# Sinkhorn's row and token sums as small fp32 products on TensorE between the experts' products, and the experts' outputs mixed from token-major tiles

## The edit

- Rows and tokens: each half of the plan (128 tokens x 16 tiles x 8 experts) is kept also turned, and the two sums of an iteration become fp32 products: two with the turned halves for the sums of the tokens (`pe_rows`), two with the plan for the tile-by-tile cross sums (`pe_cross`), and one that adds the tiles of an expert (`pe_fold`). VectorE is left with reciprocals and small masks. Two iterations run ahead of step 3, the rest one a step, with a step without one after each span.
- The guarded iteration's maximum over partitions is made by a transpose, a reduction and a product instead of GpSimd's reduction.
- `narrow` takes the product tiles as weights, so that its result has tokens on partitions; the transposes fall away, and VectorE mixes experts 0 to 6 in steps 26 to 32 and the last from the bank.
- End part: all four up products and their gelu move from the chosen experts into the stage before, and warm-up products (`keep_running`) are added or moved in the front, in latent attention and ahead of the zero count.

```diff
-MIX_STEP = 23
-UP_EARLY = 2
-FIRST_STEP, PACE = 0, (1, 1)
+UP_EARLY = FC
+PER_HALF = P // E0
+HALVES = NT // PER_HALF
...
+                p.keep_running(bank[VALUES], 4 if b < LAST else 14)
...
+                p.keep_running(bank[VALUES], 3)
...
+                    p.keep_running(bank[OWN_TURN], 6)
...
+        self.step_of = [i if i < self.AHEAD else i + 1 + sum(n < i for n in self.span_end) for i in range(self.iterations)]
+        self.at = {n: i for i, n in enumerate(self.step_of)}
+        self.ends_at = {self.step_of[i]: span for i, span in self.span_end.items()}
+        self.started = lambda i: sum(n <= i for n in self.span_start)
+        self.ended = lambda i: sum(n < i for n in self.span_end)
 
...
+        dve.wait_ge(S["cols_turned"], 1)
+        c.link(v.tensor_reduce(self.peak[:, :], self.cols_turned, AX, ALU.max))
+        v.tensor_scalar(self.peaks[:, :], self.p.ident[0:E0, 0:E0], self.peak[:, 0:1], 1.0 / SHARE, ALU.mult, ALU.mult).then_inc(S["peaks_spread"], 1)
+        dve.wait_ge(S["col_maxed"], 1)
...
+        if span < len(self.SPANS):
+            act.wait_ge(S["turned"], span + 1)
+            a(self.turned[:].rearrange("p h t -> p (h t)"), self.blocks, ACT.Copy).then_inc(S["placed"], 1)
...
-    def pool_maxima(self, pool):
-        for i in range(self.GUARDED):
-            pool.wait_ge(self.S["col_peaked"], i + 1)
-            self.nc.gpsimd.partition_all_reduce(self.col_max[:, :], self.col[:, :], P, RMAX).then_inc(self.S["col_maxed"], 1)
-
...
-    def dve_sums(self, c, i):
-
-        v, S, dve, scaled, plan = self.nc.vector, self.S, c.eng, self.scaled, self.e
+    def pe_turn(self, pe, span):
+
+        pe.wait_ge(self.S["opened"], span + 1)
+        for h in range(HALVES):
+            last = self.nc.tensor.transpose(self.blocks[:, h * P:(h + 1) * P], self.half(h), self.p.ident[:, :])
+        last.then_inc(self.S["turned"], 1)
+
+    def pe_rows(self, pe, i):
+
+        S = self.S
+        pe.wait_ge(S["placed"], self.started(i))
+        pe.wait_ge(S["cols_scaled"], i - self.ended(i))
+        for h in range(HALVES):
+            last = self.nc.tensor.matmul(self.rows[:, h * PER_HALF:(h + 1) * PER_HALF], self.turned[:, h, :], self.col_scale[:, :], start=True, stop=True)
+        last.then_inc(S["rows_summed"], 1)
+
+    def pe_cross(self, pe, i):
+
+        S = self.S
+        pe.wait_ge(S["placed"], self.started(i))
+        pe.wait_ge(S["rows_scaled"], i + 1)
+        for h in range(HALVES):
+            last = self.nc.tensor.matmul(self.cross, self.half(h), self.row_scale[:, h * PER_HALF:(h + 1) * PER_HALF], start=(h == 0), stop=(h == HALVES - 1))
+        last.then_inc(S["crossed"], 1)
+
+    def pe_fold(self, pe, i):
+
+        S = self.S
+        pe.wait_ge(S["gathered"], i + 1)
+        if i in self.span_end:
+            self.nc.tensor.matmul(self.total, self.p.share[:, :], self.spread[:, :], start=True, stop=True).then_inc(S["totaled"], 1)
+        else:
+            self.nc.tensor.matmul(self.sum, self.p.same_expert[:, :], self.part[:, :], start=True, stop=True).then_inc(S["folded"], 1)
+
+    def dve_rows(self, c, i):
+
+        v, S = self.nc.vector, self.S
         if i in self.span_start:
-            dve.wait_ge(S["opened"], self.span_start[i] + 1)
-            rows = plan
+            c.eng.wait_ge(S["opened"], self.span_start[i] + 1)
+            c.link(v.tensor_reduce(self.row[:, :], self.e[:], AX, ALU.add))
+            sums = self.row[:, :]
         else:
-            dve.wait_ge(S["col_totaled"], self.GUARDED + i)
-            c.link(v.reciprocal(self.col_scale[:, :], self.total))
-            c.link(v.tensor_tensor(scaled[:], plan[:], self.by_col(self.col_scale), ALU.mult))
-            rows = scaled
-        last = v.tensor_reduce(self.row[:, :], rows[:], AX, ALU.add)
+            c.eng.wait_ge(S["rows_summed"], i + 1 - self.started(i))
+            sums = self.rows
+        v.reciprocal(self.row_scale[:, :], sums).then_inc(S["rows_scaled"], 1)
+
+    def dve_columns(self, c, i):
+
+        v, S, p = self.nc.vector, self.S, self.p
+        c.eng.wait_ge(S["crossed"], i + 1)
+        gather = v.scalar_tensor_tensor(out=self.own_tile[:, :], in0=self.cross, scalar=1.0, in1=p.same_tile[:, :], op0=ALU.mult, op1=ALU.mult,
+                                        accum_out=self.part[:, :])
         if i in self.span_end:
-            last.then_inc(S["closed"], 1)
-            dve.wait_ge(S["closed"], self.span_end[i] + 1)
+            c.link(gather)
+            v.tensor_scalar(self.spread[:, :], p.same_expert[:, 0:E0], self.part[:, 0:1], None, ALU.mult).then_inc(S["gathered"], 1)
         else:
-            c.link(last)
-        c.link(v.reciprocal(self.row_scale[:, :], self.row[:, :]))
-        c.link(v.tensor_tensor(scaled[:], plan[:], self.by_row(self.row_scale), ALU.mult))
-        v.tensor_reduce(self.col[:, :], self.columns(scaled), AX, ALU.add).then_inc(S["col_summed"], 1)
+            gather.then_inc(S["gathered"], 1)
+            c.eng.wait_ge(S["folded"], i + 1 - self.ended(i))
+            c.link(v.reciprocal(self.inverse[:, :], self.sum))
+            v.tensor_scalar(self.col_scale[:, :], p.same_tile[:, :], self.inverse[:, 0:1], 1.0 / SHARE, ALU.mult, ALU.mult).then_inc(S["cols_scaled"], 1)
 
     def dve_absorb(self, c, span):
 
         v, la, S = self.nc.vector, self.p.la, self.S
+        c.eng.wait_ge(S["rows_logged"], span + 1)
+        c.link(v.tensor_tensor(la[:], la[:], self.by_row(self.row_log), ALU.add))
         c.eng.wait_ge(S["logged"], span + 1)
-        c.link(v.tensor_tensor(la[:], la[:], self.by_row(self.row_log), ALU.subtract))
         v.tensor_tensor(la[:], la[:], self.by_col(self.col_log), ALU.subtract).then_inc(S["absorbed"], 1)
...
-    yT, xn = p.Z[:].rearrange("p n d -> p (n d)").rearrange("p (e t) -> p e t", e=E0), p.x4
+    y, xn = p.Z[:].rearrange("p (e t) d -> p e t d", e=E0), p.x4
...
+    MIX_STEP = max(ends_at, default=STEPS - 10) + 2
+    MIXED_AT = {MIX_STEP + TOP + e: e for e in range(E0 - 1)}
...
+            def widen(n, matrix, o):
+
+                e, c = n // FC, n % FC
+                for i, (of_weight, of_token) in enumerate(SPLIT):
+                    last = nc.tensor.matmul(o[:, :], matrix[of_weight][:, e, c * P:(c + 1) * P], p.XT_parts[of_token][:, :],
+                                            start=(i == 0), stop=(i == len(SPLIT) - 1))
+                return last
 
             def narrow(n):
 
@@ -848,41 +895,56 @@
                 pe.wait_ge(S["multiplied"], n + 1)
                 if c == 0 and e:
                     pe.wait_ge(S["y_taken"], e)
-                nc.tensor.matmul(bank[Y][:, :], down[:, e, c, :], product[n % RING][:, :], start=(c == 0), stop=(c == FC - 1)).then_inc(S["narrowed"], 1)
-
-            def turn(e):
-
-                pe.wait_ge(S["y_taken"], e + 1)
-                if e:
-                    pe.wait_ge(S["mixed"], e)
-                elif plan:
-                    pe.wait_ge(plan.S["logged"], len(plan.SPANS))
                 for t in range(TT):
-                    last = nc.tensor.transpose(bank[TURN][:, t * P:(t + 1) * P], yT[:, e, t * P:(t + 1) * P], p.ident[:, :])
-                last.then_inc(S["y_turned"], 1)
+                    of_tile = slice(t * P, (t + 1) * P)
+                    last = nc.tensor.matmul(bank[Y][:, of_tile], product[n % RING][:, of_tile], down[:, e, c, :], start=(c == 0 and t == 0),
+                                            stop=(c == FC - 1 and t == TT - 1))
+                last.then_inc(S["narrowed"], 1)
 
             for n in range(STEPS):
-                widen(n)
-                if plan and n == 1:
-                    p.keep_running(bank[Y], 26)
-                for i in range(plan.GUARDED if plan and n == 1 else 0):
-                    plan.pe_total(pe, i)
-                for i in hooks.get(n - 1, ()):
-                    plan.pe_total(pe, plan.GUARDED + i)
+                i = at.get(n) if plan and n > plan.AHEAD else None
+                starts = plan and i in plan.span_start
+                if i is not None and not starts:
+                    plan.pe_rows(pe, i)
+                if plan and n % FC == 0:
+                    pe.wait_ge(p.w1_split, 2 * (n // FC) + 2)
+                if n >= PAIRS_UP:
+                    pe.wait_ge(S["multiplied"], n - PAIRS_UP + 1)
+                widen(n, gate, bank[n % PAIRS_UP * 2])
+                if starts:
+                    plan.pe_turn(pe, plan.span_start[i])
+                elif i is not None:
+                    plan.pe_cross(pe, i)
+                widen(n, up, bank[n % PAIRS_UP * 2 + 1]).then_inc(S["upped"], 1)
+                if starts:
+                    plan.pe_cross(pe, i)
+                elif i is not None:
+                    plan.pe_fold(pe, i)
                 if n >= LAG:
                     narrow(n - LAG)
-                for e in mix_at.get(n, ()):
-                    turn(e)
-            for i in hooks.get(STEPS - 1, ()):
```

(177 more changed lines are left out.)

59 lines of the change are left out of this document (19 added, 40 removed).

## What the kernel has to compute

```python
la = -(xf @ gate_W.T) / 0.05                             # 4096 tokens x 8 experts
for _ in range(20):
    la = la - logsumexp(la, axis=-1, keepdims=True)      # over the experts of a token
    la = la - logsumexp(la, axis=-2, keepdims=True)      # over the tokens of an expert
pi = exp(la); _, top_idx = top_k(pi, 2)
g, u = einsum('nd,efd->enf', xf, W_gate), einsum('nd,efd->enf', xf, W_up)   # f = 512
y = einsum('enf,edf->end', silu(g) * u, W_down)
out = sum over k of y[top_idx[:, k], n] * pi[:, k:k + 1]
# second mixture (16 experts of 32 hidden units): route of the two best experts per token,
h = gelu(x @ w1 + b1); out = (h masked by the chosen tokens) @ w2 + b2; z = layernorm(x + out)
```

## Where the time went without the edit

| | before |
|---|---|
| median of 3 runs | 338.76 us (338.28 to 339.68) |
| profiled execution | 339.95 us; span of the slowest core 338.4 us, of the others 325.8 to 332.0 us |
| busy, share of that span | PE 82%, DVE 66%, ACT 36%, POOL 22% |

### Profiler output for the unedited kernel

One profiled execution on the slowest core, in us unless ns is written; L12 is line 12 of the kernel. 1 busy time (PEld: TensorE's weight loads), 2 busy tenths in 40 slices (PEclk: granted clock), 3 DMA queues, 4 the chain that ended last, 5 costly groups with the idle time before them and its releaser, 6 DMA issues. The chain is left out here.

```text
span 338.4 us, 4329 instructions; the slowest of 8 cores (325.8 to 338.4 us)
## 1 busy us (share of the span) xinstructions
PE 279.0 (82%) x1431; PEld 189.2 (56%) x1431; DVE 221.7 (66%) x619; ACT 121.0 (36%) x224; POOL 75.2 (22%) x96
## 2 busy tenths in 40 slices
PE   8966988999968697879799999797888998884950
PEld 3534988999844454545456764454555564442450
DVE  3885452589983988989877654595996561056350
ACT  1570153244421325342544223211125547713400
POOL 2450061334700570000000000048541111102020
PEclk9997985579999659999999999899897999998785
DMA  6877799000000000000000000027767000000001
GB/s 188 209 229 152 202 320 326 23 0 1 2 0 1 0 2 1 0 0 0 2 0 1 0 2 1 0 74 167 160 162 187 3 2 4 1 2 0 0 1 39
DMA packets 15693, 20.83 MB, mean 62 GB/s; under 512 B 3600, under 2 KB 9888, under 8 KB 15664
## 3 DMA queue, kind: packets, MB, share of 16 engines
q1 hardware_dynamic: 14880, 19.37, 21.6%
q10 hardware_dynamic: 784, 1.11, 1.5%
HBM read 13.86 MB, written 0.26 MB: 42 GB/s over the span
## 5 line engine op out<-in xcount | busy, mean ns | idle before, releaser
L90 PE MATMUL bank<-ballast 128*128 128x512 bf16 x158 | 40.9, 412 | 1.4 <-POOL ballast L181 1.4
L841 PE MATMUL bank<-XT_high,own_w_high 128*128 128x512 f32 x64 | 36.4, 569 | 3.2 <-PEq L161 3.2
L903 ACT ACTIVATE own_ffn_silu<-bank 128x512 f32<-128x512 f32 x32 | 18.7, 597 | 47.0 <-PE bank L841 47.0
L851 PE MATMUL bank<-own_ffn_product,own_w_raw 128*128 128x512 f32 x64 | 35.0, 635 | 0.2 <-ACT Z L897 0.2
L1366 DVE TENSOR_REDUCE own_la_latent_peak<-bank 128x1 f32<-128x512 f32 (+3 forms) x44 | 26.8, 638 | 11.4 <-PE bank L1213 10.9
L964 DVE TENSOR_TENSOR own_ffn_product<-own_ffn_silu,bank 128x512 f32<-128x512 f32 x32 | 21.7, 681 | 11.4 <-DVE XB L951 5.7
L1325 ACT ACTIVATE own_la_prob<-bank 128x512 f32<-128x512 f32 (+1 forms) x44 | 23.2, 559 | 16.1 <-PE bank L1235 10.5
L90 PEld LDWEIGHTS bank<-ballast 128*128 128x128 bf16 x158 | 16.5, 106 | 21.4 <-issue 7.2
L841 PE MATMUL bank<-XT_high,own_w_low 128*128 128x512 f32 x64 | 26.6, 416 | 0.0
L841 PE MATMUL bank<-XT_low,own_w_high 128*128 128x512 f32 x64 | 26.4, 413 | 0.0
L1129 POOL TENSOR_TENSOR own_la_parts<-own_la_kr,own_la_parts 128x512 fp32r<-128x512 f32 x2 | 2.5, 1274 | 100.6 <-ACT own_la_parts L1338 100.6
(11 more groups left out here) (326 smaller groups left out, 602.2 us busy)
## 6 DMA issues: line engine op xcount, KB each, us to landing
own_w_raw<-in_ffn_w SPq DMA_DIRECT2D x8, 768.0 KB, 14.2
own_la_stack<-own_la_parts SPq DMA_DIRECT2D x20, 128.0 KB, 2.5
own_la_stack<-Z SPq DMA_DIRECT2D x20, 128.0 KB, 2.4
X<-in_x SPq DMA_DIRECT2D x8, 256.0 KB, 7.1
w_wk<-in_wk SPq DMA_DIRECT2D x1, 512.0 KB, 7.7
w_wqT<-in_wqT SPq DMA_DIRECT2D x1, 512.0 KB, 7.5
w_wv<-in_wv SPq DMA_DIRECT2D x1, 512.0 KB, 6.4
w_wo<-in_wo SPq DMA_DIRECT2D x1, 512.0 KB, 6.7
```

Of the source, the lines that this page charges most:

```text
L90: self.nc.tensor.matmul(bank[:, :], self.ballast[:, 0:P], self.ballast[:, :], start=True, stop=True)
L841: last = nc.tensor.matmul(o[:, :], matrix[of_weight][:, e, c * P:(c + 1) * P], p.XT_parts[of_token][:, :], start=(i == 0), stop=(i == len( ...
L851: nc.tensor.matmul(bank[Y][:, :], down[:, e, c, :], product[n % RING][:, :], start=(c == 0), stop=(c == FC - 1)).then_inc(S["narrowed"], 1)
L903: a(silu[n % 2][:, :], bank[n % PAIRS_UP * 2][:, :], ACT.Silu).then_inc(S["silued"], 1)
```

## Timing with the edit

Slower: a run takes 3.7% more time than it did.

| | before | changed |
|---|---|---|
| median | 338.52 us (4 runs, 338.24 to 339.68) | 351.75 us (4 runs, 349.90 to 354.79) |
| ratio to before | | 1.0373, 95% interval 1.0294 to 1.0452 |
| profiled execution: fastest and slowest core | 325.8 and 338.4 us | 338.4 and 350.0 us |

The kernel became 3.7% slower, where 3% faster had been forecast.

What follows compares the result with a forecast made beforehand. The prediction took TensorE to bound the Sinkhorn steps at 3.3 us. Savings of 5 (VectorE's last product) + 2.5 (last mix) + 3 (end part) = 10.5 us gave 328.5 us, between 320.5 and 336, with a chance of 0.92 for faster.

Steps and rivals of the forecast that it cites:

- That VectorE set the pace before and TensorE would now: Sinkhorn steps: VectorE's products stand 3.13 us apart without idle time; after the change TensorE bounds them at 3.3 us.
- Five small fp32 products a step at an estimated 0.21 us: Sinkhorn steps on TensorE: five products cost 1.05 us together, on top of 2.24 us, so 3.3 us a step.
- That 17 such steps and three without would run through in 64 us at full clock: Experts' stage from step 3: 17 steps at 3.3 us, three at 2.24, some plan turning; 64 us, up to 179.
- strongest counter-case: TensorE-VectorE chain not hidden, or low clock in first steps: 0.9 us more on 17 steps, 343 us; slower 0.05.
- step 3 would begin 15 us after the stage: Experts' stage, after two iterations run ahead in the open: the start of step 3 was placed near 115 us.
- where 1.5 was forecast: Before step 3: the wait of 3.39 us for GpSimd's maximum shrinks to about 1.5 us.
- 2.5 us from the last mix: Last mix, 4.65 us behind VectorE's last product: needs neither copy nor transposes, about 2.5 us less.
- 3 us from the end part: End part: masked products waited 5.24 us for TensorE behind two up products and warm-ups; about 3 us goes.
- under 1 us elsewhere: Latent attention and the front: change by under 1 us either way.
- last nine steps: End of the experts' stage, after the 20 steps: nine steps take 20 us, from 179 to 199.
- The gain of 5 us that was forecast for the last product of VectorE: Experts' stage: VectorE's last product starts near 200.5 us instead of 205.57, about 5 us earlier.

## Afterwards

### Why the prediction was wrong

The main cause of the slowdown: at two of the span starts (and once more at the end of the last span) ScalarE's work for the plan stands ahead of its copy of an expert's output. TensorE waits 1.87, 1.87 and 3.07 us for that copy, and its granted clock falls from 1.00 to 0.50 behind the first two waits on all eight cores and behind the third on three. TensorE now sets the pace of these steps, so a Sinkhorn step takes 6.40 us at the low clock for 3.39 at the full one. Moving the spans so that two of the waits vanish, with everything else kept, took the kernel from 1.0373 to 0.9807 of the time before. Filling all three waits with idle products, so that only the low clock went, took it to 0.9851.

- **That VectorE set the pace before and TensorE would now.** Right. Before, products of VectorE stood 3.13 us apart without idle time; after, VectorE is busy for 1.67 to 3.89 us of 8 in these steps, and TensorE for 7.38 to 8.00.
- **Five small fp32 products a step at an estimated 0.21 us, so 3.3 us a step.** Nearly right: 3.39 us against 2.27 without them, so 1.12 us for the five. Over 17 steps the difference is 1.5 us.
- **That 17 such steps and three without would run through in 64 us at full clock.** This step failed, and it decided the sign: these 20 steps took 76.0 to 84.4 us by core. With the spans moved they took 65.9 to 66.0 us, and with the waits kept but filled 69.9 to 70.1, so about 4 us went to two waits and 6 to 14 us to the low clock. The sum had TensorE's and VectorE's work of a step, but not ScalarE's order around a span's end: table load, two logarithms, exponential, a new wait for the turned plan, a copy, a second table load of 1.28 us, a late silu, and only then the copy that frees the accumulator (at the end of the last span there is no turned plan and no silu ahead of it, but both table loads). The three waits sum to 6.8 us. The low clock behind them is dearer: on the slowest core the whole stage fell from 135.5 to 119.4 us when the waits were filled, 16 us. The prediction named the low clock as its strongest counter-case, but looked for it in the first steps, at 0.9 us a step and with a chance of 0.05; it costs 3.0 us a step.
- **Why the same clock had cost little before.** The kernel before had a low stretch too: on its slowest core the granted clock was 0.50 from about 112 to 126 us, behind a wait of 3.12 us for VectorE's column sums, and the products of VectorE stood 4.05 us apart there (lines below) instead of 3.13. The step had 0.9 us to lose, not 3.0, as TensorE had slack. The change spent that slack, and a clock fall that was cheap became the dearest item. The Trainium skill (TensorE: Matmul & The Clock Gate, What's actually happening) calls the throttled state the default, which activity releases; the traces agree that idleness brings the low level, 0.50, and that filling the waits keeps 1.00.

```profile
120.01 0.67 DVE L964 TENSOR_TENSOR own_ffn_product<-own_ffn_silu,bank 128x512 f32<-128x512 f32 x1
...
124.06 0.68 DVE L964 TENSOR_TENSOR own_ffn_product<-own_ffn_silu,bank 128x512 f32<-128x512 f32 x1
```

- **That step 3 would begin 15 us after the stage.** This term was too small as well: step 3 began 20.3 us after the stage on the slowest core (113.95 from 93.62), and 20.2 to 21.8 us on the others, where the kernel before took 15.7 to 17.9. VectorE waited 3.77 us for the logarithm of the first total: the small product for it stood behind the third widening and eight warm-up products that took 3.07 us. The chain that replaces GpSimd's maximum did shorten that wait, from 3.39 to 2.19 us (98.72 to 100.91), where 1.5 was forecast. But the wait for the logarithm had been 0.92 us in the kernel before, so more than the gain was given back one product later.
- **2.5 us from the last mix, 3 us from the end part, under 1 us elsewhere.** From the last product to the layernorm's variance 7.1 to 7.2 us became 5.4 to 5.5, so 1.7 us. The end part gained 4 to 6 us, more than forecast: on the slowest cores the way from the test for zeros to the masked products went from 8.42 to 5.23 us, with a wait for TensorE of 1.35 us for 5.24. Latent attention, where warm-up products were added, took from 0.8 us less to 3.5 us more by core, 1.9 us more in the mean, which is also more than forecast: on core 1 the time between the second and third rounding of the score peaks went from 11.47 to 14.82 us. The front seems to have gained: the latest core entered the experts' stage at 95.6 us for 100.0. With everything changed but the experts' stage the slowest core was 6 to 10 us behind the fastest in four runs, for 11 to 17 in seven runs of the kernel before.
- **What is left without the waits.** With the spans moved the kernel still took 334.5 us, where the rest of the change alone took 328.8. The new stage takes 113.9 us at its best and 119.1 at its worst, against 111.2 to 113.4. TensorE's wide products part it (us, range over the cores):

```
                                    forecast   before        spans moved
stage's beginning to step 3         15         15.7 - 17.9   18.7 - 21.8
steps 3 to 22                       64         65.0 - 65.9   65.9 - 66.0
last nine steps                     20         22.1          22.7 - 25.6
```

The Sinkhorn step at full clock (3.39 us) is no shorter than the old one (3.13), so the 20 steps win nothing. The last nine hold the wait of 3.07 us, and on three cores the clock fell during it. The gain of 5 us that was forecast for the last product of VectorE was thus not there even at full clock: steps 3 to 22 take as long as before within about 1 us, and step 3 begins later than before. With two of the three waits gone, this exchange of VectorE's time for TensorE's still doesn't pay.

### What to carry to other kernels

When work moves from an engine that sets the pace to one that had slack, the slack it uses up may be what had hidden waits and low-clock stretches, as it was here; price the new step at the low clock as well, here 6.40 us for 3.39. Then follow the third engine, whose busy time doesn't change (ScalarE had 121.0 us before and after): at each place where it does something rare (a table switch, a span's end), ask which short copy behind it frees a buffer for the engine that now sets the pace. If such a wait can't be moved away, try filling it: here that made it no longer and kept the clock.

### What the runs showed of the hardware

- Behind waits of 1.87 and 0.62 us, 1.25 us of work apart, the clock fell from 1.00 to 0.50 on all eight cores, at both places. The second wait isn't needed for it: on core 1 the clock was 0.50 from 125.7 us on, and that wait lasted from 125.76 to 126.38. A wait of 0.62 us alone, at the third span's start and three times in the kernel with moved spans, did not bring it down. Nor did the 2.4 to 2.9 us of each 15 in which TensorE idled on the slowest core of the kernel before, spread over all steps (from 130 to 175 us, clock 1.00).
- The length of a wait didn't decide alone. During or right behind the one of 3.07 us the clock fell on three of eight cores in the changed kernel and on three of eight with the spans moved; at one of 3.12 us early in the kernel before it fell on all eight. Why was not tried.
- Once down, the clock stayed down under full load. On core 3 TensorE shows busy for 8.00 of 8.00 us in three windows in a row at 0.53, 0.50 and 0.69, though the same steps hold 1.00 once they have it. The Trainium skill, in the section named above, says that activity releases the throttle; here, behind the waits of 1.87 us, it took from about 7 to about 20 us of nearly uninterrupted work, by core. Why the cores differ was not tried.
- The load of ScalarE's table took 1.28 us each of the eight times in this stage, twice at every span's end, and both stand ahead of the copy that TensorE waits for. The Trainium skill (ScalarE activation tables: per-element evaluation and per-set limits, What a function is on this engine) puts it at 1283 ns; the trace agrees.
